# Blocks 4 to 7 of the last sum: scaled by a diagonal product on TensorE in place of a ScalarE fill, with a new order of the last turn

### Which function is being tuned?

```
w, idx = jax.lax.top_k(scores, 2);  w = w / w.sum(-1, keepdims=True)
h = silu(h1) * h3                    # per expert: 512 -> 256
y = einsum('eth,ehd->td', h * cw.T[:, :, None], W2) + cw @ b2
return x + (y + z)                   # z: the shared expert
```

### Which lines change?

Blocks 4 to 7 get `row0` by a product with `diag(share1)` that is summed in the same bank as the placing product; blocks 0 to 3 have both rows added by VectorE. ScalarE's fills are gone. The diagonals are written by VectorE in turn 30. ScalarE's order in turn 32 changes, and so do the filler products of TensorE.

```diff
-BY_DVE = 1
+BY_DVE = NB // 2
+        diag = {i: w2[:, RING - 2 + i // 4, (i // 2) % 2, 256 * (i % 2) + P:256 * (i % 2) + 2 * P] for i in range(BY_DVE, NB)}
-        last_bank = [bank[i] for i in (4, 1, 3, 5, 7, 0, 2, 6)]
+        last_bank = [bank[i] for i in (0, 1, 3, 5, 7, 2, 4, 6)]
@@ ScalarE
-                if j < LAST:
-                    hidden(j, j % 2)
+                hidden(j, j % 2)
                 if j:
                     if j - 1 >= YS:
                         act.wait_ge(y_out[(j - 1) % YS], 16 * ((j - 1) // YS))
                     result(j - 1, (j - 1) % 2, (j - 1) % YS)
-                if j == LAST:
-                    hidden(j, j % 2)
...
             result(LAST, LAST % 2, LAST % YS)
...
-            for i in range(BY_DVE, NB):
-                act.wait_ge(back_in[i], 16)
-                if i == NB - 1:
-                    act.wait_ge(y_ready, R2 + LAST)
-                    hold(act)
-                a.activation(last_bank[i][:, :], back[i][:, 0, :], ACT.Identity, scale=share[:, i, 1:2]).then_inc(bank_filled, 1)
@@ VectorE
-                if j == EX:
-                    R2 = dve.value_load(rounds_sb[0:1, 1:2], min_val=1, max_val=OVER)
+                if j == EX - 1:
+                    for i in range(BY_DVE, NB):
+                        ins = v.tensor_scalar(diag[i], ident[:, :], share[:, i, 1:2], None, ALU.mult)
+                    ins.then_inc(diag_ready, 1)
+            R2 = dve.value_load(rounds_sb[0:1, 1:2], min_val=1, max_val=OVER)
@@ TensorE
                 if j == LAST:
-                    keep_busy(bank[5], 10)
                     down_of(j - 1)
-                    whole_bank(bank[1])
-                    whole_bank(bank[5])
+                    keep_busy(bank[5], 8)
...
-            keep_busy(bank[0], 7)
-            whole_bank(bank[0])
+            keep_busy(bank[5], 14)
             down_of(PAIRS)
...
-            for i in range(NB):
-                if i >= BY_DVE:
-                    pe.wait_ge(bank_filled, i - BY_DVE + 1)
-                t.matmul(last_bank[i][:, :], place_last[i], ysb[LAST % YS], start=(i < BY_DVE), stop=True, skip_group_check=True).then_inc(last_ps, 1)
+            for i in range(BY_DVE):
+                t.matmul(last_bank[i][:, :], place_last[i], ysb[LAST % YS], start=True, stop=True).then_inc(last_ps, 1)
+            pe.wait_ge(diag_ready, 1)
+            for i in range(BY_DVE, NB):
+                t.matmul(last_bank[i][:, :], place_last[i], ysb[LAST % YS], start=True, stop=False)
+                pe.wait_ge(back_in[i], 16)
+                t.matmul(last_bank[i][:, :], diag[i], back[i][:, 0, :], start=False, stop=True).then_inc(last_ps, 1)
```

More of the change, by code:

```diff
@@ L297, in moe_gnn @@
             "zero_ready", "zero_out", "share_out", "share_at_ready", "wsh_in"))
-        last_places, last_ps, bank_filled = sem("last_places"), sem("last_ps"), sem("bank_filled")
+        last_places, last_ps, diag_ready = sem("last_places"), sem("last_ps"), sem("diag_ready")
         x_final = sem("x_final")
@@ L765, in _ @@
                     over_silu(j, j % 2, 0)
-                    R2 = act.value_load(rounds_sb[0:1, 1:2], min_val=1, max_val=OVER)
                 else:
@@ L770, in _ @@
             result(LAST, LAST % 2, LAST % YS)
+            R2 = act.value_load(rounds_sb[0:1, 1:2], min_val=1, max_val=OVER)
             with act.If(R2 > 1):
@@ L1510, in down_of @@
                     over_down(j, j % 2)
-            def whole_bank(b):
-                t.matmul(b[:, :], ident[:, :], hraw[1], start=True, stop=True)
             pe.wait_ge(vs_ready, NB)
```

### What did one profiled run look like?

How to read it: one execution, slowest core, us unless ns; L and a number is a source line. 1 busy time by engine, 2 the same in 40 slices (tenths; PEclk the granted TensorE clock), 3 DMA queues, 4 the chain that set the end, 5 groups by cost and what they waited for, 6 DMA issues and landing times.

```text
span 436.1 us, 6543 instructions
## 1 busy us (share of the span) xinstructions
PE 399.0 (92%) x1898; PEld 210.0 (48%) x1899; DVE 212.8 (49%) x696; ACT 156.5 (36%) x387; POOL 173.4 (40%) x275
## 2 busy tenths in 40 slices
PE   6989999999999998999999999989878879888985
PEld 5667768665655556434344344334433333333431
DVE  8999899136566676541332332331233222212446
ACT  8758786223233220323233233222221231232232
POOL 2789985315655635632432332231132122211100
PEclk9989999999999998999999999999999998998999
DMA  7999971400004572899999999999999999999378
GB/s 238 214 338 409 406 264 52 132 36 24 25 27 156 208 295 59 216 338 407 402 408 405 409 403 409 407 407 406 408 404 410 403 407 406 406 399 376 145 276 306
DMA packets 44022, 129.15 MB, mean 296 GB/s; under 512 B 8054, under 2 KB 9270, under 8 KB 43858
## 3 DMA queue, kind: packets, MB, share of 16 engines
q1 hardware_dynamic: 38242, 120.45, 73.2%
q0 software_dynamic: 5744, 8.28, 5.3%
HBM read 119.64 MB, written 17.85 MB: 315 GB/s over the span
## 4 chain that ended last, share of the span: by engine, by line
PE 75%; issue 7%; DVE 6%; DMA 6%; POOL 3%; SPq 1%; ACT 1%; DVEq 1%; ACTq 0%; POOLq 0%
PE bank L1468 24%; PE bank L1334 13%; PE bank L1498 11%; PE bank L1283 6%; PE bank L1256 5%; PE bank L1490 4%; PE bank L1459 3%; DMA A<-nx_rows,A 2%; DMA w<-totals 2%; PE bank L1322 2%; PE bank L1355 1%; POOL slots L531 1%; PE bank L1343 1%; DVE stats L811 1%; POOL A L586 1%
## 5 line engine op out<-in xcount | busy, mean ns | idle before, releaser
L1128 DVE SCALAR_TENSOR_TENSOR osl<-bank,b13T,osl 128x64 f32<-128x64 f32 x128 | 27.5, 277 | 159.9 <-ACT osl L733 159.9
L1468 PE MATMUL bank<-w,xhT 128*64 128x512 f32 x352 | 85.5, 630 | 13.7 <-issue 12.6
L726 ACT COPY xh<-bank 128x512 f32<-128x512 f32 x33 | 19.3, 585 | 144.7 <-PE bank L1468 141.7
L1334 PE MATMUL bank<-HW,AT 128*128 128x512 f32 x128 | 58.2, 592 | 0.0
L1468 PEld LDWEIGHTS bank<-w,xhT 128*64 128x64 f32 x352 | 26.6, 143 | 58.3 <-issue 55.8
L590 POOL DMA_INDIRECT totals<-GW,A x16 | 16.2, 1011 | 85.9 <-PE bank L1459 62.7
L590 POOL DMA_INDIRECT totals<-osl,A x16 | 16.2, 1012 | 73.8 <-PE bank L1459 64.4
L1498 PE MATMUL bank<-w,osl 128*64 128x512 f32 x176 | 41.9, 594 | 0.5 <-DVE osl L1128 0.5
L586 POOL DMA_INDIRECT A<-nx_rows,A x33 | 34.1, 1034 | 12.2 <-issue 9.6
L1334 PEld LDWEIGHTS bank<-HW,AT 128*128 128x128 f32 x128 | 22.9, 191 | 21.0 <-issue 21.0
L642 ACT ACTIVATE osl<-iota,eT 128x128 f32<-128x128 f32 x90 | 27.8, 387 | 9.8 <-PE bank L1283 9.8
(11 more groups left out here) (238 smaller groups left out, 599.0 us busy)
## 6 DMA issues: line engine op xcount, KB each, us to landing
w<-in_L_ffn_W_dram SPq DMA_DIRECT2D x66, 1024.0 KB, 19.4
A<-in_L_ffn_W_dram SPq DMA_DIRECT2D x15, 1024.0 KB, 18.9
HW<-in_L_ffn_W_dram SPq DMA_DIRECT2D x10, 1024.0 KB, 18.7
AT<-in_L_ffn_W_dram SPq DMA_DIRECT2D x5, 1024.0 KB, 20.1
totals<-w SPq DMA_DIRECT2D x1, 4096.0 KB, 26.6
w<-totals SPq DMA_DIRECT2D x8, 512.0 KB, 7.8
out_dram<-X SPq DMA_DIRECT2D x8, 256.0 KB, 2.3
X<-in_x_dram SPq DMA_DIRECT2D x3, 512.0 KB, 9.4
```

Of the source, the lines that this page charges most:

```text
L1128: ins = v.scalar_tensor_tensor(hT[b][:, m, CAP * h:CAP * h + CAP], bank[4][:, (HC + m) * P + CAP * h:(HC + m) * P + CAP * h + CAP], b13T[: ...
L1334: ins = t.matmul(bank[4 + s % 2][:, :], AT[:, s % 2, k, :], HW[:, k, :], start=(k == 0), stop=(k == NB - 1))
L1468: ins = t.matmul(bank[2 + b][CAP * h:CAP * h + CAP, :], xe[b][:, c, CAP * h:CAP * h + CAP], up_w[v][:, h, :, c, :], start=(c == 0), stop=( ...
```

### What were the times without the change?

| | us |
|---|---|
| median of 3 runs (lowest to highest) | 436.45 (435.95 to 437.81) |
| the profiled execution | 437.81, span 436.1 |
| PE, DVE, ACT, POOL busy | 399.0, 212.8, 156.5, 173.4 |
| the 8 loads of `back` are issued | 415.73 to 419.85 |
| VectorE's last addition ends | 433.34 |
| granted TensorE clock, 396 to 402 | 0.79 |
| granted TensorE clock, 402 to 436 | 1.00 |

### What was predicted before the run?

Bound by the end chain: ScalarE's turn 31 copy, GpSimd's scatter, eight loads, then VectorE, ending last. 436.45 + 5.2 (later loads) + 0.9 (VectorE's additions) = 442.5 us, 8 in 10 between 440.5 and 445.0.

### Did it help?

The kernel now needs 1.4% more time.

The kernel takes 443.12 us after the change (median of 4 runs, 442.3 to 443.75), beside 437.13 us for the kernel before, timed on the same chip. The ratio is 1.0141, 95% interval 1.0108 to 1.0175: slower by 4.7 to 7.6 us. (Ratios and their intervals are estimated from all runs of a pair and can differ a little from the quotient of the two medians.) The forecast was 442.5 us, 440.5 to 445.0.

What follows compares the result with a forecast made beforehand.

Steps and rivals of the forecast that it cites:

- The delay of the loads: Kernel's end: ScalarE's turn 31 copy waits for the last up products, so scatter and loads shift 5.2 us later.
- the start of the last up products: Last turn on TensorE: about 0.7 us earlier, whole-bank products (1.88 us) giving way to eight filler transposes (1.0 us).
- VectorE's additions: Final sum: three more additions of 0.75 us make 2.25 us; load waits absorb up to 1.4, leaving 0.9 us.
- The diagonals: VectorE before the final sum: building the diagonals fits in its slack; no time added.
- The relief of ScalarE: Final sum: seven ScalarE fills go, but none was the slower side; no term in the sum.
- TensorE standing still before the loads: Before blocks 4 to 7: some 4 us idle; with a clock below 1, its products could add 1 to 3 us.
- The strongest way to the other side: Kernel's end: if the scatter's landing does not hold the loads, about 436 us; no separate chance given.

### Why was the prediction right?

**The main cause.** ScalarE used to copy the result of turn 31 as soon as TensorE had it; the change made it wait for the up products of the last turn, which the loads of the final sum have no need of. That copy is followed by a scatter, and the scatter by the loads of 4 MB. This reordering alone, made in the kernel before, took 442.03 us beside 436.52 (ratio 1.0131); taken out of the kernel after, it left 437.68 us beside 436.52 (ratio 1.0034), where the whole change measured 1.0141. With the ten filler transposes that the change had taken out ahead of the down products of turn 31 put back, it was 442.80 us with the new order and 437.56 with the old. So the order costs 5.2 to 5.5 us by the medians, with the old final sum and with the new. The cause was as forecast. That the total came so near (442.5 us forecast, 443.12 measured) is partly luck: in the profiled execution the loads came 1.1 us later than forecast, and what follows them took 1.2 us less than forecast.

What lies ahead of the down products of turn 31 moves from execution to execution: they start anywhere from 408.16 to 411.26 us. Counted from their start, the profiled executions compare so:

| | median, us | down products' start to the last addition's end | more than before |
|---|---|---|---|
| kernel before | 436.52 | 23.36 | |
| before, copies in the new order | 442.03 | 29.01 | 5.65 |
| before, VectorE's three more additions | 438.23 (beside 437.23) | 23.91 | 0.55 |
| kernel after | 443.12 (beside 437.13) | 29.65 | 6.29 |
| after, ten fillers put back | 442.80 | 30.33 | 6.97 |
| after, copies in the old order | 437.68 | 24.09 | 0.73 |
| after, both put back | 437.56 | 24.08 | 0.72 |

What follows takes the steps one by one.

**The delay of the loads, forecast 5.2 us.** The profiled execution shows 6.31 us (415.73 to 422.04). The step that missed is the start of the last up products. It was forecast 0.7 us earlier than before (whole-bank products of 1.88 us out, filler transposes of 1.0 us in; the difference of these two is 0.9). They began 0.5 us later (414.11 against 413.58), because the down products of turn 31 took 3.50 us instead of 1.95. The stretch around them, in the kernel after, had this granted clock (busy us by engine, then clock, DMA share, GB/s):

```profile
410.00:412.00 2.00, 2.00 (x3) 0.68 (x2) 2.00 (x8) 0.00 (x0) 0.00 (x0) 0.50 0.46 181
412.00:414.00 2.00, 2.00 (x10) 1.23 (x8) 0.01 (x1) 0.00 (x0) 0.00 (x0) 0.66 0.05 18
```

A granted clock of 0.50 is the lower of TensorE's two levels, 1.2 GHz; TensorE had stood idle for 1.77 us before the down products. It need not fall there: with ScalarE's order put back and the same fillers still missing, the products took 1.96 us at a clock of 1.00:

```profile
407.00:410.00 3.00, 1.84 (x5) 0.87 (x6) 2.52 (x11) 0.19 (x1) 0.98 (x1) 1.00 0.49 200
410.00:414.00 4.00, 4.00 (x25) 1.81 (x23) 0.52 (x3) 0.58 (x1) 0.98 (x1) 1.00 0.08 30
```

The kernel before has such a stretch too (clock 0.79), ahead of the part where the change acts. Over the timed runs the fillers made no difference that shows: the kernel after measured a ratio of 1.0141 without the ten and 1.0128 with them, and with the old copy order 1.0034 without and 1.0033 with them. The missing fillers alone do not bring the low clock, then, and most likely the extra 1.5 us belongs to that execution. It is not shown that they never matter: these intervals reach 1.1 to 1.7 us to either side, so the times cannot exclude a cost of 1 us or somewhat more. In the page "TensorE: Matmul & The Clock Gate" (Part 1: The HAM clock gate, "What's actually happening") the Trainium skill says of the start of a kernel that the number of slow products varies from run to run of one kernel. The traces here, near the end of two kernels that differ only in the order of the two copies, fit that: 3.50 and 1.96 us for the same four instructions behind nearly the same pause (1.77 and 1.76 us).

With the clock at 1.00 (the kernel after with the ten fillers back) the copy of turn 31 came 7.00 us after the start of its down products, against 2.06 us before: a delay of 4.94 us, near the forecast of 5.2. The last up products started 0.84 us earlier there than before, counted from the down products' start.

**VectorE's additions, forecast +0.9 us.** The size was right and the overlap was missed. The forecast set three additions of 0.75 us against 1.4 us of waits for loads, and held that the late loads have nothing to catch up with. In the kernel after, VectorE's stretch from the first addition to the end of the last was 13.78 us instead of 12.77: 1.01 us more. But its first addition started 3.49 us after the loads' issue (425.53 - 422.04) and not 4.84 (420.57 - 415.73). Before, the last turn's product on VectorE had stood in the way; now it was done at 421.26, long before the first row landed. That 1.35 us pays for the additions, and from the loads' issue to the last addition's end it is 0.34 us less than before (17.27 for 17.61).

With loads and fillers as before the late loads hide nothing. There the new final sum had a ratio of 1.0033 (1.0008 to 1.0059), about 1.4 us, or 1.0 us between the medians. In its trace VectorE's stretch is 1.0 us longer (13.77 us), and 0.36 us of that is a wait for the last of TensorE's twelve products. Another 0.47 us passes ahead of the first addition, where a register load now stands. Against that the last turn's product ended 0.83 us earlier (9.85 us behind the start of the down products, 10.68 before). The net is the 0.7 us of the table, which lies inside the interval of the times (0.3 to 2.6 us). The additions alone in the kernel before lengthened VectorE's stretch by 0.53 us (12.77 to 13.30), but the time did not settle it (1.0016, 0.9983 to 1.0049). How the cost divides is therefore read from traces and not shown by times.

**The diagonals, forecast to fit into VectorE's slack.** They took VectorE 0.86 us in turn 30, and its wait for ScalarE before its next product, of turn 31, shrank from 4.17 to 3.38 us. They fitted.

**The relief of ScalarE, forecast to be worth nothing.** Seven fills of 0.69 us went away. The kernel with the new final sum and the old order was not faster than the one before, so no gain from it shows; the work went to TensorE, whose products then stood in the chain that ended last, at full clock. The forecast had feared that only for a clock below 1.

**TensorE standing still before the loads, named as a possible 1 to 3 us.** In the kernel after it stood still for 3.02 us and its products then ran at a clock of 1.00: no cost. In the profiled execution with the ten fillers back it stood still for 4.22 us, the clock averaged 0.64 between 430 and 433 us, and VectorE's last addition waited 1.0 us for it. The mechanism exists; in the timed runs no such cost can be told from the rest.

**The strongest way to the other side** was that the loads do not hang on that scatter. They do: in all three kernels with the new order the chain passes from ScalarE's copy through a scatter of 2.23 us to the loads.

### What carries over to other kernels?

When two pieces of work are ready for an engine at different times, look at what each one releases, not at which belongs to the newer turn. Here a 0.6 us copy released a scatter and 4 MB of loads, and standing behind a copy whose input came 5 us later it delayed all of them by that much. Changes bundled with a reordering should be timed apart: the new final sum, which was most of the diff, cost 1.0 to 1.4 us by itself, and the reordering 5.2 to 5.5.

### What did the runs show of the hardware?

TensorE's clock dropped for some microseconds in different places of otherwise alike executions, each time behind a stretch with little or no work on it: 0.79 at 396 to 402 us in the kernel before (0.07 us of products between 392 and 394), 0.50 at 410 to 412 in the kernel after (1.77 us idle), 0.64 at 430 to 433 in the kernel after with ten more fillers (4.22 us idle), 0.50 at 428 to 434 in the kernel before with the new order (1.13 us of products between 424 and 428). Such a pause does not always bring a drop: behind 1.76 us idle the clock stayed at 1.00 in the kernel after with the old order. Whether a drop costs anything depended on where it fell. On the chain it cost 1.5 us once and about 1.0 us once; in the kernel before with the new order the final sum took 17.48 us from the issue of its loads, with a drop in the midst of it, against 17.61 without. The profiles of the kernels before and after alone would have suggested that the missing fillers were to blame for the 3.50 us. A second kernel without them ran the same products at full clock, and the times of four kernels, in two pairs, show no cost of leaving them out, to within some 1.5 us.
